# A four-stage conditioned block on one core: chunk 0's first steps placed beside attention's last and moved to VectorE, and other places for norms, turns and statistics among the gate and up layers

## The chip, the core and the metric
The kernel runs on one core of a Trainium2 chip. The metric is the device time of one execution in microseconds (us). Times before: median of three runs 780.13 us (779.83 to 782.85). The engines are TensorE (PE in the rows, PEld its weight loads), VectorE (DVE), ScalarE (ACT), GpSimd (POOL) and SyncE (SP), which issues all DMAs.

## The reference
Input `x` is 2 x 1024 tokens of 256 features, with a condition vector of 64 numbers per batch. Four blocks follow each other:

```python
# L0: attention and gated layer, both behind a conditioned RMS norm
x = x + a_alpha * attention(gamma * rms(x) + beta)          # 16 heads of 16, softmax over 1024 keys
x = x + f_alpha * ((silu(n @ gate.T) * (n @ hidden.T)) @ out.T + out_b)   # n = gamma2 * rms(x) + beta2
# L1: layer norm over the features, times weight, plus bias, plus tanh(condition), times weight, plus bias
# L2: RMS norm, up layer to 2 x 1024, h = val * gelu(gate), h rounded to 8 bits per token,
#     down layer with weights rounded to -1, 0, 1, plus the residual
# L3: x + relu(x @ Wd_b.T + bd) @ Wu_b.T + bu, with Wd_b, Wu_b generated from the condition
```

## The kernel before
Activations lie transposed: features on the 128 partitions (two halves, `k` or `f`), tokens along the free dimension, in four chunks of 512 tokens (`c` = 0 to 3; two per batch). Each full-precision product is three matmuls, on a high and a low part of both factors (`three`, L364 to L366). So each operand is first split: `*_hi` is the value rounded to the matmul's format, `*_lo` the rest.

**Attention** runs in 16 units (4 heads, 512 queries) of 8 key tiles: 128 steps `g`. A step on TensorE is `values(g)` (eight matmul rows of the trace, L1796), then `beside`: four scores (L1780), each with an exponential on ScalarE (L1140), and up to four half rows of maxima (L1735) which VectorE reduces (L1412). When no rows are left, `hold_row` (L1805) issues filler matmuls. `ROWLESS` of the changed kernel is the last step with such items beside it, 116. In step 119 TensorE also does the one-column matmul of `wsum` (L2032), which VectorE's `mean_down` (L1404, L1407) waits for; GpSimd's `make_ternary` (L954, L957, L960, three passes over 128 x 2048) waits for `mean_down`.

**After attention** all engines walk one list, `schedule()`. Each engine takes from each entry its own part, in the list's order, so the list is the program order of every engine. Its backbone is slots: G (one pair of gate and hidden products for one of 8 blocks, per chunk) and U (one pair of up products for one token tile and half). `ORDER` is G0 G1 G2 U0 G3 U1 U2 U3. Other steps are hung behind slots by the tables `NORM_AT`, `LAYER_AT`, `ADAPTER_AT` and `WAY_BACK`: the number is how many slots behind the start of the part (or tile) a step stands. The steps are:

- N1 (attention output times inverse denominators), N2 (`o4_hi`), N3 (`o4_lo`); W (output projection, two halves `f`), W1 (residual, VectorE, L1475), W2 (square, ScalarE, L1162).
- S (mean of squares on TensorE, L1886), S1 (root on ScalarE, L1203, with a table load), S2 (reciprocal on VectorE, L1480), SB (spread to all partitions, TensorE, L1895), S3 (product, VectorE, L1446), S4 (`n_hi` and the full value in `sq`, two ScalarE activations each, L1213, L1217), S5 (`n_lo`, VectorE, L1504). V, V1 ... and R, R1 ... are the same for the layer norm and the up layer's norm; M is the mean of the pair sum E2 (L1879), M1 its subtraction (L1483), M2 and V4 are squares.
- In G: silu (ScalarE, L1229), `gf` (VectorE, L1518); H: `g_hi` (ScalarE, L1235), `g_lo` (VectorE, L1524); O: output product. E, E1: scaled output (ScalarE, L1243) and residual (GpSimd, L1073).
- In U: gelu (L1250), `ht` (L1543). Q: the rounding, seven VectorE operations from L1553 to L1570; Q1 (ScalarE); T (turn on TensorE, copy on ScalarE), D (down product; scaled by ScalarE into `ytok`), Z (turn back, TensorE L1963, residual on VectorE L1577).
- X1, X2, L, L1, L2, Y, Y1: the adapter of block L3. L2 writes `dnf`, which is the buffer of E2's pair sum; it waits for the latest mean M ahead of it (`mean_read`).

The first 13 steps (N1 to S5 of chunk 0) are special: TensorE and ScalarE take them in the middle of attention, at places that `EARLY_AFTER` gives; VectorE takes them behind its last row of maxima. The PSUM banks 0 to 3 belong to the pairs, 4 and 5 to O; W, M, S, SB, T, D, Z and so on take banks 6 and 7 in turn (`misc`), and from `out_read` on 4 and 5 too. Each waits until the previous holder's reader is done. The chunks' `o_c` and `l_c` are loaded by SyncE (`load_chunk`), GpSimd multiplies them for chunks 1 to 3 (L1059).

Of the kernel before, what the change touches and what calls it, by code (L numbers as in the profile page):

```python
# [36 lines left out]
ALU = mybir.AluOpType  # L37
# [6 lines left out]
KD = D // P  # L44
# [35 lines left out]
NORM_AT = {1: (0, 1, 1, 3, 3, 4, 4, 5, 5, 5),  # L80
           2: (0, 0, 1, 3, 3, 4, 4, 5, 5, 5),
           3: (0, 0, 0, 1, 2, 3, 3, 4, 6, 6)}
# [6 lines left out]

ADAPTER = ("X1", "X2", "L L1 L2", "Y Y1")  # L90
ADAPTER_AT = {0: (1, 2, 2, 5),
# [4 lines left out]
WAY_BACK = {0: (2, 5, 6, 6),  # L96
# [97 lines left out]
def build(nc, x_in, cond_in, condw_in, condt_in, condb_in, vecs_in, w1_in, wo_in, ffn_in, up_in, down_in,  # L194
          hyp_in, wd_in, bdd_in, wu_in, bdu_in, ident_in, out):
    ctx = ExitStack()
    with ctx:
# [264 lines left out]
        plan = windows(items)  # L462
        seq = {item: n for n, item in enumerate(items)}
# [30 lines left out]
        def slot_of(quad):  # L494
# [5 lines left out]
        TAIL = STEPS - KT  # L500

        EARLY_AFTER = {TAIL - 2: [("N2", 0)], TAIL: [("W", 0)], TAIL + 1: [("W2", 0)],
                       TAIL + 2: [("S", 0)], TAIL + 3: [("S1", 0)], TAIL + 4: [("SB", 0)],
                       TAIL + 5: [("S4", 0)]}
# [79 lines left out]
        out_read = steps.index(("E1", NCH - 1))  # L584
# [34 lines left out]
        with nc.Block() as block:  # L619
# [464 lines left out]
            def _(act):  # L1084
# [86 lines left out]
                def take(st):  # L1171
# [33 lines left out]
                    elif kind in ("S4", "R4"):  # L1205
# [5 lines left out]
                        for k in range(KD):  # L1211
                            if kind == "S4":
                                nc.scalar.activation(  # L1213
                                    n_hi[:, n % 2, k], xn[:, k], ACT.Identity,
                                    bias=cv[:, FB, k, b:b + 1],
                                    scale=cv[:, FG, k, b:b + 1]).then_inc(n_hi_done, 1)
                                nc.scalar.activation(  # L1217
                                    sq[:, k], xn[:, k], ACT.Identity,
                                    bias=cv[:, FB, k, b:b + 1],
                                    scale=cv[:, FG, k, b:b + 1]).then_inc(hf_done, 1)  # L1220
                            else:
                                nc.scalar.activation(
                                    n_hi[:, n % 2, k], xn[:, k], ACT.Identity,
                                    scale=norm_s[:, k, b:b + 1]).then_inc(n_hi_done, 1)
# [108 lines left out]
                for m in range(JH * STEPS):  # L1333
# [13 lines left out]
                    if m % JH == 0:  # L1347
                        for st in EARLY_AFTER.get(m // JH - 1, ()):
                            if st[0] == "W2":
                                act.wait_ge(gen_step, 20)  # L1350
                            take(st)
# [6 lines left out]
            def _(dve):  # L1358
# [92 lines left out]
                def take(st):  # L1451
# [3 lines left out]
                    if kind == "N1" and not c:  # L1455
# [3 lines left out]
                                                ALU.mult).then_inc(onorm_done, 1)  # L1459
                    elif kind == "N3" and not c:  # L1460
                        dve.wait_ge(onorm_done, 1)
# [10 lines left out]
                    elif kind == "W1":  # L1472
                        for f in range(KD):
                            dve.wait_ge(w_ready, 2 * c + f + 1)
                            nc.vector.scalar_tensor_tensor(  # L1475
                                xc[:, f], ps[:, misc_bank(("W", c), f), :], cv[:, AA, f, b:b + 1],
                                xc[:, f], ALU.mult, ALU.add).then_inc(x1_done, 1)
                    elif kind in ("S2", "V2", "R2"):
# [165 lines left out]
            def _(pe):  # L1644
# [217 lines left out]
                def take(st):  # L1862
                    kind, c = st[0], st[1]
                    b = c // 2
                    if kind == "W":
# [5 lines left out]
                        for f in range(KD):  # L1871
                            fs = slice(f * P, (f + 1) * P)
                            three(pe, take_misc(st, f), [
# [151 lines left out]
                for g in range(STEPS):  # L2025
# [12 lines left out]
                    for st in EARLY_AFTER.get(g, ()):  # L2038
                        if st[0] == "W":
                            pe.wait_ge(tern_step, 1)  # L2040
                        take(st)
# [75 lines left out]
```

## Time and profile before
| | |
|---|---|
| median of three runs | 780.13 us (779.83 to 782.85) |
| the profiled execution's own time | 781.38 us |
| its span, first to last instruction | 779.6 us |
| mean granted TensorE clock | 0.979 |
| TensorE busy | 727.5 us (93%) |
| VectorE busy | 526.2 us (68%) |
| ScalarE busy | 498.6 us (64%) |
| GpSimd busy | 144.4 us (19%) |

Attention's last value matmul starts at 449.21 us, the first gate pair at 451.87. The busy shares are averages over stages. Matmul records overlap a little, and a record's duration is not its distance to the next; distances are taken between starts.

### The profile page before, as it was taken

The numbers are of one execution on the slowest core, as the hardware profiler recorded it, in microseconds if no ns is written. First come the engines' busy times: TensorE is split into PE (matmuls) and PEld (weight loads), VectorE is DVE, ScalarE is ACT, GpSimd is POOL, SyncE is SP. The second block draws the span as 40 slices with busy tenths as digits, with TensorE's granted clock in tenths as the row PEclk, the third lists the DMA queues.
The fourth block names the chain that finished last, engine by engine and source line by source line (L and its number), as shares of the span: only waits on it lengthen the run. The fifth ranks groups of instructions, "written<-read, shape, count | busy, mean of one in ns | idle before, by whom it ended". The sixth has DMA issues, their size and how long they took to land.

```text
span 779.6 us, 11621 instructions
## 1 busy us (share of the span) xinstructions
PE 727.5 (93%) x4194; PEld 429.0 (55%) x4194; DVE 526.2 (68%) x646; ACT 498.6 (64%) x852; POOL 144.4 (19%) x135
## 2 busy tenths in 40 slices
PE   7798999999999999999999799899998799989996
PEld 5665344434344443443433368687777577667784
DVE  4476778888988888898882124444655545777776
ACT  4563778778777777777777735346435644657654
POOL 5276102020111100000056245301120001100110
PEclk9999999999999999999999879999999999999999
DMA  5799592634627361430043014010000000000001
GB/s 168 174 305 285 184 274 89 139 90 138 142 79 218 101 144 36 145 63 12 12 127 77 0 42 141 1 55 1 1 0 1 0 1 1 28 1 2 28 1 54
DMA packets 43303, 65.43 MB, mean 84 GB/s; under 512 B 22664, under 2 KB 25480, under 8 KB 39624
## 3 DMA queue, kind: packets, MB, share of 16 engines
q1 hardware_dynamic: 43248, 64.71, 29.7%
q8 instruction: 33, 0.54, 0.3%
q14 instruction: 22, 0.18, 0.1%
HBM read 44.83 MB, written 19.53 MB: 83 GB/s over the span
## 4 chain that ended last, share of the span: by engine, by line
PE 76%; DVE 9%; ACT 6%; issue 4%; POOL 2%; DMA 2%; SPq 1%; DVEq 0%; ACTq 0%; POOLq 0%
PE ps L1780 18%; PE ps L1796 15%; PE ps L364 9%; PE ps L365 8%; PE ps L366 8%; PE ps L1735 8%; DVE neg_max L1412 2%; PE ps L1758 2%; PE ps L1895 1%; PE ps L1955 1%; ACT probs L1140 1%; DMA d_im<-qk_sb 1%; DVE amax L1553 1%; DMA k_st<-d_im 1%; DVE ht L1567 1%
## 5 line engine op out<-in xcount | busy, mean ns | idle before, releaser
L1412 DVE TENSOR_REDUCE neg_max<-ps 128x1 f32<-128x1024 f32 x256 | 300.9, 1218 | 61.5 <-PE ps L1735 61.1
L1140 ACT ACTIVATE probs<-ps 128x512 f32<-128x512 f32 x512 | 264.9, 604 | 67.5 <-PE ps L1780 67.4
L1780 PE MATMUL ps<-q_st,k_st 50*128 50x512 f32 x384 | 145.4, 453 | 7.8 <-ACT probs L1140 7.3
L1796 PE MATMUL ps<-probs,v_aug 128*17 128x512 f32 x1024 | 136.5, 605 | 0.7 <-ACT probs L1140 0.7
L1780 PEld LDWEIGHTS ps<-q_st,k_st 50*128 50x128 f32 x384 | 64.8, 185 | 118.4 <-ACT probs L1140 106.3
L1735 PE MATMUL ps<-k_st,q_st 48*128 48x512 f32 x384 | 117.1, 441 | 4.3 <-DMA k_st<-d_im 3.1
L1518 DVE TENSOR_TENSOR gf<-act_sb,ps 128x512 f32<-128x512 f32 x32 | 22.0, 686 | 71.2 <-ACT act_sb L1229 71.1
L1735 PEld LDWEIGHTS ps<-k_st,q_st 48*128 48x128 f32 x384 | 52.6, 186 | 18.1 <-DVE neg_max L1412 7.1
L364 PE MATMUL ps<-n_hi,ffn_hi 128*128 128x512 f32 x128 | 54.3, 424 | 0.8 <-issue 0.8
L364 PE MATMUL ps<-up_hi,n_hi 128*128 128x512 f32 x128 | 53.4, 417 | 0.3 <-DVE ht L1543 0.3
L365 PE MATMUL ps<-n_hi,ffn_lo 128*128 128x512 f32 x128 | 51.9, 405 | 0.0
L366 PE MATMUL ps<-n_lo,ffn_hi 128*128 128x512 f32 x128 | 51.7, 404 | 0.0
L366 PE MATMUL ps<-up_lo,n_hi 128*128 128x512 f32 x128 | 50.4, 394 | 0.0
L365 PE MATMUL ps<-up_hi,n_lo 128*128 128x512 f32 x128 | 50.3, 393 | 0.0
L1780 PE MATMUL ps<-q_spare,k_spare 50*128 50x512 f32 x128 | 47.9, 447 | 0.0
L1543 DVE TENSOR_TENSOR ht<-act_sb,ps 128x512 f32<-128x512 f32 x32 | 21.9, 684 | 37.0 <-ACT act_sb L1250 36.8
L1229 ACT ACTIVATE act_sb<-ps 128x512 f32<-128x512 f32 x32 | 19.1, 597 | 41.7 <-PE ps L366 41.6
L1735 PE MATMUL ps<-k_spare,q_spare 48*128 48x512 f32 x128 | 41.4, 438 | 0.0
L1780 PEld LDWEIGHTS ps<-q_spare,k_spare 50*128 50x128 f32 x128 | 21.6, 184 | 35.4 <-ACT probs L1140 33.3
L1250 ACT ACTIVATE act_sb<-ps 128x512 f32<-128x512 f32 x32 | 19.0, 594 | 31.5 <-PE ps L366 31.3
L923 POOL CAST ffn_hi<-unit_raw 128x768 fp32r<-128x768 f32 x8 | 6.6, 826 | 161.6 <-DMA unit_raw<-in_ffn 161.6
L1068 POOL TENSOR_TENSOR o_lo<-x_t,o_hi 128x1024 fp32r<-128x1024 f32 x3 | 7.2, 2397 | 150.3 <-ACT o_hi L1185 150.3
(196 smaller groups left out, 1173.7 us busy)
## 6 DMA issues: line engine op xcount, KB each, us to landing
hyp_w<-in_hyp SPq DMA_DIRECT2D x16, 1024.0 KB, 6.6
d_im<-qk_sb SPq DMA_DIRECT2D x24, 256.0 KB, 4.7
k_st<-d_im SPq DMA_DIRECT2D x12, 384.0 KB, 8.9
q_st<-d_im SPq DMA_DIRECT2D x10, 384.0 KB, 5.8
d_im<-qk_sb SPq DMA_DIRECT2D x24, 128.0 KB, 2.6
d_im<-qk_more SPq DMA_DIRECT2D x12, 256.0 KB, 4.0
unit_raw<-in_ffn SPq DMA_DIRECT2D x8, 384.0 KB, 4.3
x_t<-in_x SPq DMA_DIRECT2D x4, 512.0 KB, 5.3
```

What stands on the lines that cost most here:

```text
L364: nc.tensor.matmul(dst, w_hi, x_hi, start=start and i == 0, stop=False)
L365: nc.tensor.matmul(dst, w_lo, x_hi, start=False, stop=False)
L366: last = nc.tensor.matmul(dst, w_hi, x_lo, start=False, stop=stop and i == n - 1)
L1140: nc.scalar.activation(probs[:, score_slot(m)], ps[:, ST_BANK + m % 3, :], ACT.Exp, scale=SCALE).then_inc(exp_done, 1)
L1229: nc.scalar.activation(dst, src, ACT.Silu).then_inc(silu_done, 1)
L1250: nc.scalar.activation(dst, src, ACT.Gelu).then_inc(gelu_done, 1)
L1412: nc.vector.tensor_reduce(neg_max[:, u % 2, col:col + 1], ps[:, bank:bank + 2, :].rearrange("p h x -> p (h x)"), axis=AX.X, op=ALU.max, ne ...
L1518: nc.vector.tensor_tensor(gf[:, n % 2], act_sb[:, u], ps[:, 2 * u + 1, :], ALU.mult).then_inc(gf_done, 1)
L1543: nc.vector.tensor_tensor(ht[:, t % 2, cs(jj)], act_sb[:, u], ps[:, 2 * u, :], ALU.mult).then_inc(ht_done, 1)
L1735: last = nc.tensor.matmul(ps[:, max_bank(n) + half, :], q_st[slot][to, at:at + P], k_st[slot][to, (2 * half + p) * CH:(2 * half + p + 1) * ...
L1780: nc.tensor.matmul(ps[:, ST_BANK + m % 3, :], k_st[slot][to, key:key + P], q_st[slot][to, at:at + CH], start=True, stop=True).then_inc(st_ ...
L1796: last = nc.tensor.matmul(ps[32 * j:32 * j + HD + 1, AV_BANK, :], v_aug[:, quad // NQ * KT + kt, quad % NQ * JH + j, :], probs[:, score_sl ...
```

## The change
Chunk 0's early steps: on TensorE, W is taken in two halves behind steps 119 and 120 (before: both behind 120), S behind 123 (122), SB behind 125 (124). ScalarE keeps only S1, behind the first exponential of step 125 (124), and no longer does N2, the square and S4. VectorE does these: N2 as a copy, behind `mean_down`; the square as a product; S4 as a tensor_scalar with two per-partition scalars and, for chunk 0, a copy to `n_hi`. For chunks 1 to 3 VectorE makes the full value in S4 and ScalarE only `n_hi`. In the list, S4 and S5 of chunks 1 and 2 stand one slot later; the norm steps of chunk 3 one slot earlier with N1 to N3 ahead of the up layers; the layer norm and up norm steps of chunks 1, 2 and 3 stand elsewhere; Z of chunk 0 one slot later; the adapter of chunk 0 one slot later. Banks 4 and 5 come into turn for the others only behind V of chunk 2.

```diff
-           2: (0, 0, 1, 3, 3, 4, 4, 5, 5, 5),
-           3: (0, 0, 0, 1, 2, 3, 3, 4, 6, 6)}
+NORM_AT = {1: (0, 1, 1, 3, 3, 4, 4, 5, 6, 6),
+           2: (0, 0, 1, 3, 3, 4, 4, 5, 6, 6),
+           3: (-1, -1, -1, 0, 1, 2, 2, 4, 5, 5)}
...
-            1: (-2, -1, -1, 0, 0, 1, 2, 3, 3, 4, 5, 5),
-            2: (-1, 0, 0, 1, 1, 2, 2, 4, 4, 5, 5, 5),
-            3: (-1, 0, 1, 2, 2, 3, 4, 5, 5, 6, 6, 6)}
+            1: (-2, -1, -1, 1, 1, 2, 3, 4, 4, 5, 6, 6),
+            2: (-1, 0, 0, 1, 1, 2, 2, 4, 4, 6, 6, 6),
+            3: (-3, -1, 0, 1, 1, 2, 3, 4, 4, 6, 6, 6)}
...
-ADAPTER_AT = {0: (1, 2, 2, 5),
+ADAPTER_AT = {0: (2, 3, 3, 5),
...
-WAY_BACK = {0: (2, 5, 6, 6),
+WAY_BACK = {0: (2, 5, 6, 7),
...
-        EARLY_AFTER = {TAIL - 2: [("N2", 0)], TAIL: [("W", 0)], TAIL + 1: [("W2", 0)],
-                       TAIL + 2: [("S", 0)], TAIL + 3: [("S1", 0)], TAIL + 4: [("SB", 0)],
-                       TAIL + 5: [("S4", 0)]}
+        EARLY_PE = {ROWLESS + 3: ("W", 0, 0), ROWLESS + 4: ("W", 0, 1), ROWLESS + 7: ("S", 0),
+                    ROWLESS + 9: ("SB", 0)}
+        EARLY_ACT = {ROWLESS + 8: ("S1", 0)}
...
-        out_read = steps.index(("E1", NCH - 1))
+        out_read = steps.index(("V", 2))
...
-                                nc.scalar.activation(
-                                    sq[:, k], xn[:, k], ACT.Identity,
-                                    bias=cv[:, FB, k, b:b + 1],
-                                    scale=cv[:, FG, k, b:b + 1]).then_inc(hf_done, 1)
...
+                    elif kind == "N2" and not c:
+                        dve.wait_ge(onorm_done, 1)
+                        nc.vector.tensor_copy(o4_hi[:], o_c[:]).then_inc(o4_hi_done, 1)
...
+                    elif kind == "W2" and not c:
+                        dve.wait_ge(x1_done, KD)
+                        dve.wait_ge(gen_step, 20)
+                        nc.vector.tensor_tensor(sq[:], xc, xc, ALU.mult).then_inc(sq_done, 1)
+                    elif kind == "S4":
+                        for k in range(KD):
+                            nc.vector.tensor_scalar(sq[:, k], xn[:, k], cv[:, FG, k, b:b + 1],
+                                                    cv[:, FB, k, b:b + 1], ALU.mult,
+                                                    ALU.add).then_inc(hf_done, 1)
+                            if not c:
+                                dve.wait_ge(hf_done, k + 1)
+                                nc.vector.tensor_copy(n_hi[:, 0, k],
+                                                      sq[:, k]).then_inc(n_hi_done, 1)
...
-                        for f in range(KD):
+                        for f in st[2:] or range(KD):
...
-                    for st in EARLY_AFTER.get(g, ()):
-                        if st[0] == "W":
+                    if g in EARLY_PE:
+                        if EARLY_PE[g][0] == "W":
                             pe.wait_ge(tern_step, 1)
-                        take(st)
+                        take(EARLY_PE[g])
```

## Rows read from the trace of the kernel before

**Rows 1.** Windows of the core: stretch, length, busy of each engine, granted clock, DMA share, GB/s

```profile
451.87:457.12 5.25, 5.25 (x12) 4.15 (x13) 0.00 (x0) 0.00 (x0) 1.14 (x1) 0.50 0.13 32
578.07:612.81 34.74, 29.73 (x151) 22.62 (x149) 25.06 (x44) 16.00 (x21) 4.15 (x3) 0.95 0.00 1
591.00:600.00 9.00, 6.82 (x28) 5.58 (x27) 4.38 (x6) 2.94 (x5) 0.00 (x0) 0.81 0.01 2
660.00:725.00 65.00, 58.57 (x370) 45.72 (x369) 48.40 (x87) 41.04 (x53) 4.38 (x3) 1.00 0.03 9
```

**Rows 2.** Timeline of TensorE, end of attention: start, length, operation, idle before

```profile
409.83 1.05 PE L1796 MATMUL ps<-probs,v_aug 128*17 128x512 f32 x8
...
412.48 1.05 PE L1796 MATMUL ps<-probs,v_aug 128*17 128x512 f32 x8
...
418.33 1.05 PE L1796 MATMUL ps<-probs,v_aug 128*17 128x512 f32 x8
...
423.93 1.05 PE L1796 MATMUL ps<-probs,v_aug 128*17 128x512 f32 x8
...
427.88 1.05 PE L1796 MATMUL ps<-probs,v_aug 128*17 128x512 f32 x8
...
439.32 1.05 PE L1796 MATMUL ps<-probs,v_aug 128*17 128x512 f32 x8
...
444.15 0.79 PE L1780 MATMUL ps<-q_st,k_st 50*128 50x512 f32 x1 [3.34 <-ACT probs L1140]
...
445.83 1.91 PE L1796 MATMUL ps<-probs,v_aug 128*17 128x512 f32 x8
...
449.21 1.91 PE L1796 MATMUL ps<-probs,v_aug 128*17 128x512 f32 x8 [0.75 <-ACT probs L1140]
451.87 0.77 PE L364 MATMUL ps<-n_hi,ffn_hi 128*128 128x512 f32 x1 [0.75 <-issue]
```

**Rows 3.** Timeline of VectorE, end of attention

```profile
417.05 1.22 DVE L1463 TENSOR_TENSOR o_lo<-o_c,o_hi 128x1024 fp32r<-128x1024 f32 x1
...
439.43 1.22 DVE L1446 TENSOR_TENSOR xn<-x_t,ps 128x1024 f32<-128x1024 f32 x1 [6.22 <-PE ps L1895]
```

**Rows 4.** Timeline of ScalarE, end of attention

```profile
424.88 1.06 ACT L1162 ACTIVATE sq<-x_t 128x1024 f32<-128x1024 f32 x1 [3.89 <-DVE x_t L1475]
```

**Rows 5.** Timeline of GpSimd, end of attention

```profile
417.24 2.89 POOL L954 TENSOR_SCALAR down<-down,wmean 128x2048 f32<-128x2048 f32 x1 [6.58 <-DVE wmean L1407]
420.20 7.12 POOL L957 TENSOR_SCALAR down<-down 128x2048 f32<-128x2048 f32 x1
427.41 7.09 POOL L960 TENSOR_SCALAR tern<-down 128x2048 bf16<-128x2048 f32 x1
```

**Rows 6.** Timelines of VectorE and GpSimd at two places where both read SBUF

```profile
487.83 2.51 DVE L1524 TENSOR_TENSOR g_lo<-gf,g_hi 128x512 fp32r<-128x512 f32 x1
...
487.43 2.36 POOL L1059 TENSOR_TENSOR o_c<-o_c,l_c 128x1024 f32<-128x1024 f32 x1 [1.78 <-DMA l_c<-d_r]
...
581.47 1.67 DVE L1570 TENSOR_SCALAR ht<-ht 128x1024 f32<-128x1024 f32 x1
...
579.59 3.00 POOL L1073 TENSOR_TENSOR x_t<-x_t,up_raw 128x512 f32<-128x512 f32 x2 [0.37 <-ACT up_raw L1243]
```

**Rows 7.** Groups of VectorE by form: shapes, count, busy us, mean ns, idle before

```profile
L1570 DVE TENSOR_SCALAR ht<-ht 128x1024 f32<-128x1024 f32 x16 | 12.1, 755 | 0.6
...
L1377 DVE TENSOR_SCALAR hf<-xn,cv 128x512 f32<-128x512 f32 x4 | 1.9, 519 | 0.0
```

**Rows 8.** Waits of TensorE, 451 to 570 us: total us, times, longest

```profile
PE ps L364 <- DVE g_lo L1524: 4.0, 3, 2.4
```

**Rows 9.** Waits of TensorE, 570 to 660 us

```profile
PE ps L1963 <- ACT ytok L1271: 4.1, 4, 1.6
PE ps L1895 <- DVE std L1480: 2.2, 1, 2.2
PE ps L1886 <- ACT sq L1162: 2.1, 1, 2.1
```

More of the change, by code:

```diff
@@ L79 @@
 NORM = ("N1", "N2", "N3", "W W1", "W2", "S S1", "S2", "SB S3", "S4", "S5")
-NORM_AT = {1: (0, 1, 1, 3, 3, 4, 4, 5, 5, 5),
-           2: (0, 0, 1, 3, 3, 4, 4, 5, 5, 5),
-           3: (0, 0, 0, 1, 2, 3, 3, 4, 6, 6)}
+NORM_AT = {1: (0, 1, 1, 3, 3, 4, 4, 5, 6, 6),
+           2: (0, 0, 1, 3, 3, 4, 4, 5, 6, 6),
+           3: (-1, -1, -1, 0, 1, 2, 2, 4, 5, 5)}
 LAYER = ("E2", "M M1", "M2", "V V1", "V2", "VB V3", "V4", "R R1", "R2", "RB R3", "R4", "R5")
 LAYER_AT = {0: (-2, -1, -1, 0, 0, 1, 2, 3, 3, 4, 5, 5),
[3 rows of a table removed]
[3 rows of a table added]
 ADAPTER = ("X1", "X2", "L L1 L2", "Y Y1")
-ADAPTER_AT = {0: (1, 2, 2, 5),
+ADAPTER_AT = {0: (2, 3, 3, 5),
               1: (1, 2, 2, 3),
@@ L462, in build @@
         plan = windows(items)
+        ROWLESS = max(g for g in range(STEPS) if plan[g + 1])
         seq = {item: n for n, item in enumerate(items)}
@@ L499, in build @@
         EARLY = len(" ".join(NORM).split())
-        TAIL = STEPS - KT
-        EARLY_AFTER = {TAIL - 2: [("N2", 0)], TAIL: [("W", 0)], TAIL + 1: [("W2", 0)],
-                       TAIL + 2: [("S", 0)], TAIL + 3: [("S1", 0)], TAIL + 4: [("SB", 0)],
-                       TAIL + 5: [("S4", 0)]}
+        EARLY_PE = {ROWLESS + 3: ("W", 0, 0), ROWLESS + 4: ("W", 0, 1), ROWLESS + 7: ("S", 0),
+                    ROWLESS + 9: ("SB", 0)}
+        EARLY_ACT = {ROWLESS + 8: ("S1", 0)}
         ol_loaded, onorm_done = sem("ol_loaded"), sem("onorm_done")
@@ L1346, in _ @@
                         generated_out(after_score[m])
[L1347 to L1350, printed above, removed]
-                            take(st)
+                    if m % JH == 0 and m // JH - 1 in EARLY_ACT:
+                        take(EARLY_ACT[m // JH - 1])
                 sums_out(UNITS - 1)
@@ L1459, in take @@
                                                 ALU.mult).then_inc(onorm_done, 1)
+                    elif kind == "N2" and not c:
+                        dve.wait_ge(onorm_done, 1)
+                        nc.vector.tensor_copy(o4_hi[:], o_c[:]).then_inc(o4_hi_done, 1)
                     elif kind == "N3" and not c:
-                        dve.wait_ge(onorm_done, 1)
                         dve.wait_ge(o4_hi_done, 1)
@@ L1870, in take @@
                         pe.wait_ge(o4_lo_done, o4_n["N2", c] + 1)
-                        for f in range(KD):
+                        for f in st[2:] or range(KD):
                             fs = slice(f * P, (f + 1) * P)
-                            three(pe, take_misc(st, f), [
+                            three(pe, take_misc((kind, c), f), [
                                 (wo_hi[:, k, fs], wo_lo[:, k, fs], o4_hi[:, k], o4_lo[:, k])
@@ L2037, in _ @@
                            g >= rows_end)
-                    for st in EARLY_AFTER.get(g, ()):
-                        if st[0] == "W":
+                    if g in EARLY_PE:
+                        if EARLY_PE[g][0] == "W":
                             pe.wait_ge(tern_step, 1)
-                        take(st)
+                        take(EARLY_PE[g])
                 pe.wait_ge(exp_done, JH * STEPS)
```

## The prediction, made before the change was run

> **What bounds the kernel now.** I read the windows by stage first, then TensorE's timeline stage by stage, then the waits, and last the other engines' timelines where TensorE stood. In attention TensorE has no gap: one step (four scores, eight value matmuls, filler) takes 12.48 - 9.83 = 2.65 us [rows 2]. After attention it is busy about nine tenths of the time, and what is missing are named waits: 2.4 us once among the gate layers [rows 8], 4.1 + 2.2 + 2.1 us from chunk 0's up layers to chunk 3's gate layers [rows 9], and 65.00 - 58.57 = 6.4 us between 660 and 725 [rows 1]. Nothing but TensorE's order and its waits sets the end; the tail behind 725 is not touched. A second cost is the clock: behind the waits of 2 us and more the granted clock falls to its half level (1.2 of 2.4 GHz). 451.87 to 457.12 ran wholly at 0.50, and 591 to 600 had 0.81, so 38% of 9 us, 3.4 us, at half, which loses 1.7 us [rows 1]. Waits of up to 1.6 us show no such fall.
>
> **Chunk 0 beside attention.** From the values at 418.33 to the first gate matmul at 451.87 lie 33.5 us [rows 2]. Over the plain 2.65 us, step 120 carries W (5.60, so 2.95 more), step 121 ScalarE's square (27.88 - 23.93 - 2.65 = 1.3) [rows 2, 4] and step 125 ScalarE's four norm activations (45.83 - 39.32 - 2.65 = 3.9, with the 3.34 us gap of TensorE in it). Steps 122 to 124 carry S, the root with its two table loads and SB.
>
> *What goes.* The square and S4 leave ScalarE: 1.3 + 3.9 us. The step at 445.83 ran at half clock and took 3.38; one value block, one score, one exponential and their handovers at full clock are about 2.1, so 1.3 less. The first two gate pairs took 5.25 us at half level; they take 2.75 at full, 2.5 less. W's two halves cost TensorE the same 2.95 us in two steps, and S, the root and SB move by one step at equal cost.
>
> *What comes.* N2 goes from ScalarE, where it had long been done, to VectorE behind `mean_down`, so behind the matmul of `wsum` in step 119. That is where N3 stood: 417.05 [rows 3]. N2 is 128x1024 with one input in SBUF; the nearest row is the 128x1024 tensor_scalar at 0.69 usual (0.755 mean) [rows 7], the upper bound is the two-input form at 1.22 [rows 3]. I take 0.7, so N2 ends at 417.75. Meanwhile GpSimd wants its first `down` pass from 417.24 [rows 5]. Today N3 holds to 418.27 and this pass, listed at 2.89 us, ends at 420.13: 1.86 us of work behind N3. That two such operations exclude each other shows elsewhere: a g_lo that is 0.69 us alone took 2.51 us from 487.83 and ended 0.55 us behind GpSimd's product of 487.43 to 489.79 [rows 6]. And who has waited goes first: GpSimd's second add waited behind one VectorE operation, got in, and the next (581.47) took 1.67 instead of 0.69 us, until that add was through [rows 6]. So the pass runs from 417.75 to 419.6, N3 to 420.7, and W's first half starts at 420.85 where it could at 418.35: a wait of 2.5 us. If N3 gets in first, it is 0.7 us. The skill speaks against this edit too: the Trainium skill, "SBUF — State Buffer", section "Who interferes with whom", has VectorE's copies in their two-port mode, and its operations with two SBUF inputs, and GpSimd lock one shared port pair for a whole instruction, whoever is first. The trace agrees (2.51 for 0.69). By that rule the wait is 2.5; with a free port it would be 0.7 and the sum 1.8 smaller, before the clock.
> A gap of 2.5 us is long enough for the clock to fall, as that of 2.4 did: 3 us at half, 1.4 us lost. Both ends, 0 and 1.7, stay in the range.
> W2's square, two SBUF inputs, meets GpSimd's two 7.1 us passes [rows 5], which slide behind N3. It waits for the end of one. It is ready at about 427.3 or later, the first pass ends near 428, the second near 435; S stands at the end of step 123, near 434 to 436. I book 0.2 us, and up to 2 in the range.
> The last wait is before the gate layers. Behind SB, VectorE now does S3 (1.22), two tensor_scalar of 128x512 (0.52 each [rows 7]), two copies of that size (bounds 0.35, half of 0.69, and 0.69; I take 0.45) and S5 (two of 0.69 less overlap, 1.35): with handovers 4.75 us from SB's end. TensorE has two value blocks and a score there and ScalarE copies the last sums out: 2.1 + 1.8 = 3.9. So G stands 0.8 us more and the last interval stays at today's 2.66.
> Sum: -1.3 - 3.9 - 1.3 + 2.5 + 1.4 + 0.2 = -2.4, and -2.5 for the first gate pairs: **-4.9**. No DMA is moved; the last sums' store comes some 3 us earlier, and GpSimd's product for chunk 1 with it.
>
> **Chunks 1 and 2 among the gate layers.** Today S4 puts four activations (2.85 us) ahead of the silu and split of the running pair. g_lo then comes late enough to meet GpSimd's chunk 2 product and TensorE waits 2.4 us [rows 8] with about 1.4 us of clock behind it. Now S4 and S5 stand behind H, ScalarE has two activations only, and g_lo is made before the product starts. Behind it n_lo is what meets the product; its reader is the first matmul of chunk 1, one output block later: 1.2 us of wait. 3.8 - 1.2 = **-2.6**. At chunk 2 there is no product; the 0.5 us wait of that place (one of the three) goes: **-0.5**.
>
> **Chunk 0's up layers to chunk 3's gate layers.** Today the three waits [rows 9] and 0.6 us ahead of W sum to 9.0 us, and the clock loses 1.7 at each of the two of over 2 us: 12.4. The edits: N, W of chunk 3 a slot earlier, the square behind E, SB behind the next pair, Z a slot behind D, V and R of chunk 1 two slots and one later. TensorE's work in between is unchanged, so I follow VectorE. From 578.07 to 612.81 it is busy 25.06 of 34.74 us [rows 1]; S4 adds 2 x 0.52. Walking the new order with these durations I find SB free, Z free, and new waits: M for the pair sum 1.6, T for the bank that M still holds (xc_done) 1.6, D for ScalarE, whose square again stands ahead of the silu, 0.9, T for the bank of V 0.45, VB for Z's add 1.2, small ones 0.2. That is 6.0, no single one over 1.7, so without a fall of the clock. 12.4 - 6.0 = **-6.4**. It is my least certain term: bounds -2 (each removed wait comes back, one fall of the clock saved) and -9.
>
> **Chunks 2 and 3 of the layer norms.** L2 of chunk 0 moves behind E2 of chunk 2 and shares its buffer, so it now waits for M of chunk 2 and holds VectorE. V of chunk 2 no longer needs bank 4, which the scaled output must leave; it waits 1.0 for its square and Y then 1.35 for that bank, where today V waits 1.5. RB of chunk 2 (1.4 today) and the chain of chunk 3 stand one slot apart from their makers. Of 6.4 us I leave 4.6: **-1.8**, bounds +1 and -4.
>
> **Sum.** 4.9 + 2.6 + 0.5 + 6.4 + 1.8 = 16.2 us. The profiled execution took 781.38 us (span 779.6); 781.4 - 16.2 = 765.2. The median is 780.13, 1.25 lower, which gives 763.9. I predict **764.0**; for this mechanism alone 758 to 769.
>
> **Rivals.**
> *Port and clock cost nothing* (N3 goes first, or the clock holds): 1.8 to 3.3 us better, 760.5 to 762. For: N3 has no gap behind N2 but a handover. Against: the 1.67 at 581.47. With the up layers at their good end, 756. Chance 0.12.
> *VectorE becomes the bound in the up layers.* Its share there is 72% already and it takes over S4, which holds the running product back; if the removed waits come back at M, T, D and VB with one of 2 us or more, that region gives 2 instead of 6.4 and the next one nothing: 770.2. For: four of my new waits are there. Against: ScalarE gives back 2 x 0.7 us per chunk. Chance 0.17.
> *The waits only move*: the tail's gain is eaten at W, and the rest comes back: 776 to 784. Chance 0.06.
> *Slower: the clock stays low through the tail.* The gap ahead of W opens at 418.4; if the half level then lasts to the gate layers, as it did from about 443.5 to 457, a step's TensorE work goes from 2.65 to some 4.9 us. Six steps lose 13.5 and W, S and SB 4, which is more than the 16.2. It decides where the half level lasts over 30 us. Against it: behind 490.49 full clock was back in about 4 us of dense work, and the steps are dense. Chance 0.05, time 781 to 790.
>
> **How the numbers follow.** Forecast 0.60. Range: from 756 (the first rival with the good bounds) to 772 (the third case of the up layers with the square's 2 us); it leaves out 0.11 of the last two, and about 0.06 of the others beyond the ends. 0.5% is 3.9 us, about what a measurement here tells from no change: faster means under 776.2. Faster 0.60 + 0.12 + 0.17 = 0.89, same 0.06, slower 0.05.
>
> **What would show it.** In the tail: N2 near 417.05 at 0.7 us, GpSimd's first pass ending before N3, a gap of TensorE near 2.5 us ahead of the first half of W and half clock behind it; no gap of 3.3 us near S4; gate pairs at full clock from the start, near 449. Among the gate layers: no wait of g_lo at chunk 1, one of about 1.2 us at the first pair of chunk 1. In the up layers: no wait at SB or Z, waits at M and T of chunk 1. The forecast is wrong if the span in front of the first gate pair is not 2 to 3 us shorter, or if waits of over 2 us remain from 570 to 660.

## The result, and the profile of the changed kernel

The changed kernel takes 772.03 us (median of 6 runs, 769.94 to 777.75), the kernel before 781.49 beside it (6 runs, 779.54 to 785.83): ratio 0.9887, 95% interval 0.9853 to 0.9921. So the change gains 9.5 us, and 16.2 were forecast; 772.03 stands at the upper end of the forecast's range, 772. The profiled execution took 773.25 us with a span of 771.4.

Two spans of single executions don't show this well. Up to step 119's value matmuls both kernels run the same instructions but for ScalarE's N2, and yet that point came anywhere from 414.62 to 424.44 us in the fourteen profiles of this study. So I split each profile at TensorE instructions that both kernels have, and compare pieces. "Step 119" is the start of its value matmuls (one step ahead of the 418.33 of [rows 2]), G.0 is the first gate pair of chunk 0, U.1 the first up pair of chunk 1, and so on (G.3 lies between U.0 and U.1). Each number is the mean of two profiles of that kernel:

| Piece | Before, us | After, us | Difference | Forecast |
|---|---|---|---|---|
| Step 119 to G.0 | 36.4 | 34.0 | -2.4 | -2.4 |
| First two pairs of G.0 | 7.8 | 7.3 | -0.6 | -2.5 |
| Third pair of G.0 to G.2 | 71.0 | 67.5 | -3.5 | -3.1 |
| G.2 to U.0 | 38.0 | 38.0 | 0 | 0 |
| U.0 to U.1 | 84.4 | 76.9 | -7.5 | -6.4 |
| U.1 to U.3 | 76.4 | 77.5 | +1.0 | -1.8 |
| U.3 to the end | 48.3 | 50.2 | +1.9 | 0 |
| Sum | 362.5 | 351.3 | -11.2 | -16.2 |

What is missing lies in three pieces: the first gate pairs (1.9), U.1 to U.3 (2.8) and the last (1.9), while the two pieces of greatest gain give 1.5 more than forecast.

The kernel before differs between its two profiles in two of these pieces: the first gate pairs take 8.28 and 7.38, and the third pair to G.2 72.24 and 69.82. The second profile has no g_lo wait of 2.4 us (its longest is 1.2) and no fall of the clock among the gate layers.

First the tail of attention. Timelines of the changed kernel's VectorE, GpSimd and TensorE, in order of time (start, length, operation, idle before):

```profile
421.79 0.67 DVE L1454 CAST o_hi<-o_c 128x1024 fp32r<-128x1024 f32 x1
421.98 2.32 POOL L953 TENSOR_SCALAR down<-down,wmean 128x2048 f32<-128x2048 f32 x1 [6.29 <-DVE wmean L1399]
422.50 2.88 DVE L1457 TENSOR_TENSOR o_lo<-o_c,o_hi 128x1024 fp32r<-128x1024 f32 x1
425.52 0.47 PE L364 MATMUL ps<-o_hi,wo_hi 128*128 128x512 f32 x1 [2.36 <-DVE o_lo L1457]
427.16 1.91 PE L1803 MATMUL ps<-probs,v_aug 128*17 128x512 f32 x8
432.43 7.09 POOL L959 TENSOR_SCALAR tern<-down 128x2048 bf16<-128x2048 f32 x1
433.46 4.55 DVE L1475 TENSOR_TENSOR sq<-x_t 128x1024 f32<-128x1024 f32 x1
444.18 0.49 PE L1787 MATMUL ps<-q_st,k_st 50*128 50x512 f32 x1 [1.70 <-ACT probs L1139]
453.95 0.53 PE L364 MATMUL ps<-n_hi,ffn_hi 128*128 128x512 f32 x1 [1.36 <-DVE n_lo L1511]
```

N2 takes 0.67, GpSimd's pass asks for the port 0.19 us into it, N3 takes 2.88 where it took 1.22 [rows 3], and W waits 2.36. The wait of 3.34 for ScalarE's activations [rows 2] is gone. The 1.70 at 444.18 is the wait for the root's table loads, which the kernel before has too, at 434.19:

```profile
434.19 0.49 PE L1780 MATMUL ps<-q_st,k_st 50*128 50x512 f32 x1 [1.69 <-ACT probs L1140]
```

Ahead of the gate layers 1.36 us are waited where 0.75 were. The square takes 4.55 beside GpSimd's pass, and nobody waits for it.

Windows of the changed kernel (stretch, length, busy of each engine, granted clock, DMA share, GB/s):

```profile
425.00:431.00 6.00, 5.48 (x23) 2.57 (x23) 1.39 (x3) 1.11 (x3) 6.00 (x1) 0.72 0.67 117
444.18:450.18 6.00, 5.96 (x38) 2.75 (x38) 0.76 (x1) 4.46 (x9) 0.00 (x0) 1.00 0.00 0
453.95:461.34 7.39, 7.30 (x24) 5.54 (x24) 0.69 (x1) 1.93 (x3) 3.09 (x3) 0.77 0.10 23
588.00:600.00 12.00, 10.25 (x54) 7.55 (x52) 11.62 (x25) 6.65 (x9) 0.00 (x0) 1.00 0.00 0
720.00:724.00 4.00, 4.00 (x12) 3.12 (x11) 3.86 (x10) 0.00 (x0) 0.00 (x0) 0.57 0.01 4
```

The clock falls behind the 2.36 us ahead of W (0.72), holds behind the 1.70, and falls again behind the 1.36 (0.77 over the first two gate pairs, where [rows 1] has 0.50 for the first of them). In the up layers of chunk 0, where [rows 1] has 0.81, it is 1.00. At 720 there is a new fall.

The waits of TensorE in the changed kernel from 453 to 570 us, from 570 to 662 and from 640 to its end (total, times, longest), the answers to [rows 8, 9]:

```profile
PE ps L364 <- DVE n_lo L1511: 1.4, 1, 1.4
PE ps L364 <- DVE g_lo L1531: 1.1, 1, 1.1
```

```profile
PE ps L1886 <- DVE sqs L1541: 1.4, 1, 1.4
...
PE ps L1954 <- DVE x_t L1490: 0.9, 1, 0.9
PE ps L1902 <- DVE x_t L1584: 0.9, 1, 0.9
PE ps L1962 <- DVE x_t L1584: 0.6, 1, 0.6
```

```profile
PE ps L364 <- DVE dn_lo L1595: 2.4, 3, 1.8
PE ps L1985 <- POOL o_lo L1067: 1.6, 1, 1.6
...
PE ps L364 <- ACT up_raw L1238: 1.2, 1, 1.2
...
PE ps L1902 <- DVE std L1487: 0.9, 1, 0.9
...
PE ps L1893 <- ACT sq L1161: 0.6, 1, 0.6
```

In the first two stages the long waits are gone, and no new one reaches 2 us. The third has two waits that the forecast doesn't have: 1.6 for o_lo of chunk 1's adapter and 1.8 for dn_lo behind it.

### The profile page after: what moved, and what is told of

Its sections match the earlier page's. It is cut to its first block, busy times and chain, and to the rows that moved or that the text cites. A ratio compares the mean times of both kernels' runs of the same rounds, so it can differ in the third digit from the quotient of the medians.

```text
span 771.4 us, 11622 instructions
## 1 busy us (share of the span) xinstructions
PE 728.4 (94%) x4194; PEld 429.0 (56%) x4194; DVE 540.6 (70%) x658; ACT 489.6 (63%) x840; POOL 145.6 (19%) x135
## 4 chain that ended last, share of the span: by engine, by line
PE 76%; DVE 10%; issue 4%; ACT 4%; DMA 3%; POOL 2%; SPq 0%; DVEq 0%; ACTq 0%; POOLq 0%
PE ps L1787 18%; PE ps L1803 16%; PE ps L364 9%; PE ps L366 8%; PE ps L365 8%; PE ps L1742 8%; DVE neg_max L1404 2%; PE ps L1765 2%; DVE amax L1560 1%; PE ps L1962 1%; PE ps L1902 1%; DMA q_st<-max_parts 1%; DVE ht L1574 1%; DVE ht L1550 1%; DMA d_im<-qk_sb 1%
## 5 line engine op out<-in xcount | busy, mean ns | idle before, releaser
L1803 PE MATMUL ps<-probs,v_aug 128*17 128x512 f32 x1024 | 138.4, 613 | 0.7 <-ACT probs L1139 0.7
L1742 PE MATMUL ps<-k_st,q_st 48*128 48x512 f32 x384 | 119.7, 451 | 4.3 <-DMA k_st<-d_im 3.4
L1742 PEld LDWEIGHTS ps<-k_st,q_st 48*128 48x128 f32 x384 | 54.4, 190 | 17.8 <-DVE neg_max L1404 6.5
L1803 PEld LDWEIGHTS ps<-probs,v_aug 128*17 128x17 f32 x1024 | 17.2, 95 | 32.7 <-issue 18.9
```

The source lines that it names most:

```text
L1742: last = nc.tensor.matmul(ps[:, max_bank(n) + half, :], q_st[slot][to, at:at + P], k_st[slot][to, (2 * half + p) * CH:(2 * half + p + 1) * ...
L1803: last = nc.tensor.matmul(ps[32 * j:32 * j + HD + 1, AV_BANK, :], v_aug[:, quad // NQ * KT + kt, quad % NQ * JH + j, :], probs[:, score_sl ...
```

## The experiments

Kernels that ran together share their runs of the kernel before: 781.95 us (25 runs) beside the first four, 783.36 (7) beside the next four, 780.66 (11) beside the last four.

**Both kernels once more.**

> The kernel before, unchanged, profiled once more. Theory 'the head varies': up to step 119 of attention nothing was edited, yet the changed kernel's profile reaches step 119 4.7 us later (420.11 against 415.37). If this is the landing of transfers differing from execution to execution, this profile's step 119 starts anywhere from 414 to 421, and the part from step 119 to the end stays within 1.5 us of 364.2. Rival 'the edit delays the head' (code layout, placement): step 119 stays within 0.5 us of 415.4. Ratio to the kernel before 1.000.

> The changed kernel once more. Head theory: its step 119 starts anywhere from 414 to 421 again, the part from there to the end stays within 2 us of 351.3, and the ratio comes out at 0.980 to 0.989. Rival (the edit delays the head): step 119 near 420 again. Second question: the gap of 1.08 + 1.47 us near the end was followed by half clock in the changed kernel's profile (756 to 764), not in that of before. If chance, it can be missing here, which gives 1.3 us.

The kernel before against itself: 1.0005 (0.9971 to 1.0039), span 783.6. The changed kernel: 770.92 us, ratio 0.9839 (0.9776 to 0.9903), span 769.6. From step 119 to the end the profiles give 360.74 and 351.30 us, 364.23 and 351.29 in the first pair. So this part repeats within 0.1 us for the changed kernel and within 3.5 for the one before.

**The tail alone.** Only chunk 0's first steps are changed; the lists of places, the bank's rule and S4 of the other chunks stay as before.

```diff
+                    elif kind == "S4" and not c:
```

> Only chunk 0's early steps are changed (W in halves, S and SB a step later, N2, the square and S4 of chunk 0 on VectorE); all lists, the bank rule and S4 of chunks 1 to 3 as before. My sum: 2.7 us less from step 119 to the first gate matmul with the wait of 2.4 us ahead of W in it, and 1 us less on the first gate pairs: 3.5 us, ratio 0.9955. Rival: the wait and its clock eat the gain: 1.000.

779.74 us, ratio 0.9967 (0.9927 to 1.0007). Step 119 to G.0 33.80 us, first gate pairs 7.40, as in the changed kernel (33.84, 7.39); all behind them as before, with the waits of [rows 9] there again (4.1, 2.2, 2.1).

**The lists alone.** The lists, the bank's rule and S4 of chunks 1 to 3, and chunk 0's first steps as before.

```diff
+                    elif kind == "S4" and c:
...
-        out_read = steps.index(("E1", NCH - 1))
+        out_read = steps.index(("V", 2))
```

> Only the lists, the bank rule and the full value of S4 on VectorE for chunks 1 to 3; chunk 0's early steps as before. From the two profiles: gate layers 4.8 less, chunk 0's up layers to chunk 3's gate layers 8.3 less, next part 0.8 more, end 2.9 more: 9.4 us less, ratio 0.988. If what was lost at the end hangs on the phase that the front gives it, then less is lost here and the ratio is 0.984. Tail and lists add up: 3.5 + 9.4 = 12.9.

773.35 us, ratio 0.9884 (0.9845 to 0.9923). Step 119 to G.0 36.51 and 8.28 as before; U.0 to U.1 76.90, U.1 to U.3 77.02. The two halves add up: 0.33% and 1.16% against the 1.1% and 1.6% of the two measurements of the whole. The lists are most of the gain. They alone take U.1 to U.3 from 76.4 to 77.0; the changed kernel has 77.2 and 77.7.

**N2 and N3 ahead of the mean.** On VectorE the splits go ahead of `mean_down`, whose result starts GpSimd's pass.

```diff
-                    if st == ("N1", 0):
+                    if st == ("N3", 0):
                         mean_down()
-                    elif st == ("N3", 0):
                         invert(QUADS - 2)
```

> The changed kernel, with VectorE's order turned: N1, N2, N3, and only then mean_down, so that N2 and N3 are through before GpSimd's passes over the down weights start. Port theory: N3 takes 1.2 us (2.9 in the changed kernel), TensorE's wait of 2.4 us ahead of W's first half goes, and the half clock behind it; from step 119 to the first gate matmul 34.0 becomes 30.5. Rival: the wait belongs to mean_down and its matmul in step 119, not to the port; then W still waits about 0.7 us or more behind that step.

766.65 us, ratio 0.9788 (0.9725 to 0.9851); step 119 to G.0 30.15. Timelines of this kernel (VectorE, GpSimd, TensorE):

```profile
421.96 1.23 DVE L1457 TENSOR_TENSOR o_lo<-o_c,o_hi 128x1024 fp32r<-128x1024 f32 x1
426.30 1.97 POOL L953 TENSOR_SCALAR down<-down,wmean 128x2048 f32<-128x2048 f32 x1 [6.21 <-DVE wmean L1399]
427.40 0.50 PE L364 MATMUL ps<-o_hi,wo_hi 128*128 128x512 f32 x1
428.36 7.12 POOL L956 TENSOR_SCALAR down<-down 128x2048 f32<-128x2048 f32 x1
428.98 1.05 PE L1802 MATMUL ps<-probs,v_aug 128*17 128x512 f32 x8
434.10 1.23 DVE L1475 TENSOR_TENSOR sq<-x_t 128x1024 f32<-128x1024 f32 x1
```

W's first half has no wait, the values behind it run at full clock, and the pass itself takes 1.97, not 2.32. The edit takes away 3.7 to 4.0 us, the wait of 2.36 and the half level behind it, for which the forecast booked 2.5 + 1.4. It removes two things at once, though: N3 no longer meets the pass (1.23 for 2.88), and N2 and N3 no longer stand behind `mean_down`, which waits for step 119 (at 424.44 here, when N3 is done). The rows divide the wait: 1.66 of the 2.36 is N3's longer time, and 0.7 its place behind `mean_down`. What the fall of the clock hangs on is not divided.

The square is as short as alone here (1.23), although it lies wholly within the listed time of GpSimd's second pass (428.36 to 435.48).

**The gap ahead of the gate layers filled.** Three matmuls of 128x256 into a free bank.

```diff
+                for _ in range(3):
+                    nc.tensor.matmul(ps[:, MAX_BANK, 0:2 * P], mean_w[:],
+                                     sel[:, 0:2].rearrange("p g x -> p (g x)"),
+                                     start=True, stop=True)
                 pe.wait_ge(exp_done, JH * STEPS)
```

> The changed kernel with three matmuls of 128x256 on constants behind the last value matmuls, into a bank that nothing uses then, in the 1.4 us gap ahead of the gate layers. Gap theory: the half clock on the first gate pairs comes from this gap; with it filled the first two pairs take 5.6 us instead of 7.1 to 7.4. Rival: it comes from the whole sparse tail (the table loads, single scores); the first two pairs stay over 7 us.

774.9 us, ratio 0.9896 (0.9825 to 0.9968). First the window of its first two gate pairs, then the windows around the first pair of chunk 1:

```profile
458.02:463.85 5.83, 5.73 (x26) 4.40 (x25) 0.69 (x1) 1.95 (x3) 1.97 (x1) 1.00 0.14 32
```

```profile
492.00:496.00 4.00, 1.93 (x9) 1.33 (x8) 4.00 (x5) 1.11 (x2) 1.88 (x1) 1.00 0.00 0
496.00:500.00 4.00, 4.00 (x12) 3.10 (x12) 0.56 (x1) 0.00 (x0) 0.00 (x0) 0.57 0.00 0
```

At full clock the two pairs take 5.83. That is 2.45 less than in the kernel before's first profile, from which the 2.5 was forecast, and 1.55 less than in its second. So the size was right for a clock that holds. That the filler is what held it, this run does not show. The kernel with X2 on VectorE (below) has the same tail without a filler and waits 1.35 us ahead of G, and yet its first two gate pairs ran at full clock:

```profile
451.58:457.38 5.80, 5.70 (x25) 4.41 (x25) 0.69 (x1) 1.95 (x3) 1.96 (x1) 1.00 0.14 31
```

Its clock had fallen behind the 1.70 instead. Of the nine profiles with the new order in the tail and no filler, three ran these pairs at full clock (5.8 us) and six did not (7.1 to 7.4); of the two with the filler both did.

The saving was lost again. The other six pairs of G.0 took 31.66 instead of 29.14, with the wait ahead of G.1 in them, and G.1 39.80 instead of 38.32. Timelines of VectorE, GpSimd and TensorE there, of this kernel and then of the changed one:

```profile
489.98 4.18 DVE L1478 TENSOR_SCALAR sq<-xn,cv 128x512 f32<-128x512 f32 x2
491.49 2.38 POOL L1058 TENSOR_TENSOR o_c<-o_c,l_c 128x1024 f32<-128x1024 f32 x1 [0.27 <-DMA l_c<-d_r]
494.08 1.28 DVE L1511 TENSOR_TENSOR n_lo<-sq,n_hi 128x512 fp32r<-128x512 f32 x2
495.51 0.47 PE L364 MATMUL ps<-n_hi,ffn_hi 128*128 128x512 f32 x1 [2.07 <-DVE n_lo L1511]
```

```profile
487.15 1.98 DVE L1478 TENSOR_SCALAR sq<-xn,cv 128x512 f32<-128x512 f32 x2
489.05 1.28 DVE L1511 TENSOR_TENSOR n_lo<-sq,n_hi 128x512 fp32r<-128x512 f32 x2
490.26 2.40 POOL L1058 TENSOR_TENSOR o_c<-o_c,l_c 128x1024 f32<-128x1024 f32 x1 [1.87 <-DMA l_c<-d_r]
490.85 2.35 DVE L1531 TENSOR_TENSOR g_lo<-gf,g_hi 128x512 fp32r<-128x512 f32 x1
```

Here a wait stands ahead of chunk 1, 2.07 us with the clock behind it, where the forecast had 1.2. The forecast let GpSimd's product meet n_lo. What it meets is the instruction ahead of n_lo, VectorE's full value in S4 (4.18 for 1.98), and n_lo, undisturbed at 1.28, comes late by it. In the changed kernel the product, which goes when its data has landed, comes as n_lo ends and holds g_lo (2.35 for 0.69), which is not waited for. Which VectorE instruction it meets is a matter of 1 to 2 us between a DMA and TensorE's progress.

**The adapter of chunk 1 a slot later.**

```diff
-              1: (1, 2, 2, 3),
+              1: (1, 2, 3, 4),
```

> The changed kernel with the adapter of chunk 1 one slot later on TensorE (L behind the next up pair, Y one later too); X1 and GpSimd's X2 stand where they were. Theory 'cover gone': TensorE's waits for o_lo (1.6) and dn_lo (1.8) go, as the removed wait of SB no longer hides them, and the half clock behind them: from the first up pair of chunk 1 to that of chunk 3 77.5 becomes 74.5, and the end 50.2 becomes 48.5. VectorE's rounding still takes 2.7 us instead of 0.7 beside GpSimd. Rival 'VectorE is the bound there': the waits appear at the next product, at most 1 us gained.

770.84 us, ratio 0.9861 (0.9803 to 0.9918). U.1 to U.3 falls to 74.27, the wait for o_lo is gone. Behind it there is a wait of 2.3 for n_hi ahead of U.3, one of 1.6 for dn_lo, and the last piece takes 50.9: from U.1 to the end 125.1 instead of 127.7. But the 127.7 has two falls of the clock in its last piece and the 125.1 has none before the last microsecond. The kernel with N2 and N3 first has the changed kernel's lists and no such fall there either, and its last piece takes 47.5; with the changed kernel's 77.2 up to U.3 that makes 124.8. So the edit moves the waits and is not shown to gain: the rival, at most 1 us, fits. This kernel's tail, with the instructions of the changed one, took 36.21 + 7.39 us instead of 33.84 + 7.39. Its window behind the same gap of 1.70 us that the changed kernel has at 444.18:

```profile
442.25:448.25 6.00, 6.00 (x27) 3.35 (x28) 0.00 (x0) 4.54 (x9) 0.00 (x0) 0.67 0.00 0
```

**X2 of chunk 1 on VectorE.**

```diff
-                    elif kind == "X2" and c < NCH - 1:
+                    elif kind == "X2" and c not in (1, NCH - 1):
```

> The changed kernel with X2 of chunk 1 on VectorE (1.2 us there) instead of GpSimd (2.4 us, holding the port against the rounding of Q, 2.7 instead of 0.7). Port theory: VectorE is 0.8 us better off on balance and the waits for o_lo and dn_lo shrink together from 3.4 to about 2; 1 to 2 us in this part, more if the clock then holds. Rival 'VectorE is the bound there': nothing is gained, since it has 1.2 us more to do ahead of the norm's product.

771.0 us, ratio 0.9877 (0.9808 to 0.9945). U.1 to U.3 rises to 81.18: the split takes 1.22 us, and L waits 5.2 for it. It stands behind the norm of chunk 3 in VectorE's order, as this stretch of VectorE's timeline shows:

```profile
710.41 1.41 DVE L1515 SCALAR_TENSOR_TENSOR n_lo<-xn,norm_s,n_hi 128x512 fp32r<-128x512 f32 x2 [0.86 <-ACT n_hi L1217]
711.74 1.22 DVE L1463 TENSOR_TENSOR o_lo<-x_t,o_hi 128x1024 fp32r<-128x1024 f32 x1
```

The port is free (the rounding L1577 takes 0.69), and that doesn't help: the edit trades a collision for a place in a queue.

**Chunk 3's layer norm at its old places.**

```diff
-            3: (-3, -1, 0, 1, 1, 2, 3, 4, 4, 6, 6, 6)}
+            3: (-1, 0, 1, 2, 2, 3, 4, 5, 5, 6, 6, 6)}
```

> The changed kernel with the places of chunk 3's layer norm as before. Segment from chunk 1's first up pair to chunk 3's: 77.2 and 77.7 us in the changed kernel, 76.4 in the one before. Theory A: in the kernel before, TensorE's waits at V (0.9) and VB (1.1) of chunk 3 covered GpSimd's split of the adapter input of chunk 1 (2.4 us); without them L waits 1.6 and Y 1.8. With the places back the waits at V and VB are there again, L waits nothing, Y about 0.8, and the segment takes 76.0 to 76.5. Theory B: the waits at L and Y come from the adapter's and the other chunks' places; then they stay at 1.6 and 1.8 and the two come on top: 78.5 to 79.5. Whole time by A within 1.5 us of the changed kernel, by B 1 to 2 us longer.

769.93 us, ratio 0.987 (0.9827 to 0.9913). From U.1 to the end 124.5, which is 3.2 less than the changed kernel's 127.7. Timelines of VectorE, GpSimd and TensorE, the changed kernel first, then this one:

```profile
710.41 2.79 POOL L1067 TENSOR_TENSOR o_lo<-x_t,o_hi 128x1024 fp32r<-128x1024 f32 x1 [52.95 <-ACT o_hi L1184]
711.03 2.73 DVE L1577 TENSOR_SCALAR ht<-ht 128x1024 f32<-128x1024 f32 x1
713.26 0.72 PE L1985 MATMUL ps<-o_lo,wd_hi 128*128 128x512 f32 x2 [1.59 <-POOL o_lo L1067]
714.28 1.21 DVE L1438 TENSOR_TENSOR xn<-x_t,ps 128x1024 f32<-128x1024 f32 x1
718.45 0.69 DVE L1595 TENSOR_TENSOR dn_lo<-sqs,dn_hi 128x512 fp32r<-128x512 f32 x1
719.20 0.51 PE L364 MATMUL ps<-dn_hi,wu_hi 128*128 128x512 f32 x1 [1.79 <-DVE dn_lo L1595]
```

```profile
703.52 0.67 PE L1893 MATMUL ps<-sq,mean_w 128*32 128x128 f32 x16 [0.94 <-ACT sq L1161]
707.43 0.69 DVE L1577 TENSOR_SCALAR ht<-ht 128x1024 f32<-128x1024 f32 x1
708.50 2.37 POOL L1067 TENSOR_TENSOR o_lo<-x_t,o_hi 128x1024 fp32r<-128x1024 f32 x1 [54.26 <-ACT o_hi L1184]
709.13 1.13 PE L1902 MATMUL ps<-std,sel 128*128 128x128 f32 x8 [1.12 <-DVE std L1487]
711.02 0.63 PE L1985 MATMUL ps<-o_lo,wd_hi 128*128 128x512 f32 x2
715.90 0.50 PE L364 MATMUL ps<-dn_hi,wu_hi 128*128 128x512 f32 x1 [0.86 <-DVE dn_lo L1595]
```

Theory A holds for the waits. (The two waits of chunk 3 that the expectation calls V and VB are those of the same chain's second half, R and RB, the norm ahead of the up layer.) With the old places R waits 0.94 and RB 1.12, GpSimd's split lies behind VectorE's rounding, L doesn't wait and Y waits 0.86. With the new ones the two waits are gone, the split and the rounding meet, the rounding takes 2.73 instead of 0.69, and the norm and dn_lo come late by as much. U.1 to U.3 took 76.95, 0.5 more than expected, since a wait of 1.0 for n_hi comes on top.

The edit is not shown to gain time by this. With the new places the piece took 77.24 and 77.71 in the changed kernel, and 77.02 with the lists alone and 76.99 with the filler: the waits that come back are as long as those that go. What the last piece saves (47.5 instead of 50.2) goes with the clock: 0.93 from 720 to 771 in the changed kernel, 1.00 from 716 to 764 here. And the clock is not shown to be this edit's doing. The kernel with the lists alone has the same two waits (1.60 and 1.79) and kept full clock behind them:

```profile
717.28:723.28 6.00, 6.00 (x30) 4.83 (x31) 5.86 (x12) 1.74 (x3) 0.00 (x0) 1.00 0.07 26
```

So did the one with the filler and the one with N2 and N3 first.

**The edits together.** N2 and N3 first and the adapter later; the same with the filler; the same with chunk 3's old places.

> The changed kernel with both single edits: on VectorE the splits N2 and N3 of chunk 0 ahead of the mean's part of the down pass, and step L of chunk 1 (with Y) a slot later. If the two gains are independent: 30.2 us from step 119's values to the first gate pair (33.8 and 34.2 in the changed kernel) and 74.3 from chunk 1's to chunk 3's first up pair (77.2, 77.7), so 3.8 and, after what Y gives back behind it, 0.5 to 2.5: 764.5 to 767. Rival: the second gives all back behind chunk 3's first up pair, and the kernel is level with the one with the first edit alone (766.7).

> As the one before, and with the three matmuls of 128x256 in TensorE's gap ahead of the first gate pair. Theory A, phase: with the fill alone the first gate pairs took 5.83 us (7.1 to 7.4 without), but VectorE's values for chunk 1 then met GpSimd's product (two activations' worth of work took 4.18 us, not 1.98), TensorE waited 2.1 and ran at half clock behind it. The product comes when its data has landed, the gate layers when TensorE gets there; here TensorE comes another 4 us earlier against the same data, so n_lo of chunk 1 is done ahead of the product or meets it by chance. If it is ahead: the whole is 1.3 to 1.6 shorter than the kernel with two edits. If it meets it: 1.5 to 2.5 longer, with a wait of 1 to 2 us at chunk 1's first pair. Theory B, the fill itself costs what it saves: level with the kernel with two edits and no wait at chunk 1's first pair.

> The kernel with two edits, with chunk 3's layer norm at its old places. Theory A: L is a slot later already, so nothing needs the cover of the waits at V and VB, and their return costs up to 2 us; 1 to 2 us longer than the kernel with two edits. Theory B: the wait for the last step of the norm of chunk 3 ahead of its first up pair (2.3 us, seen with L a slot later) goes or shrinks with it, and the two are level.

| Kernel | Median, us | Ratio (interval) | Step 119 to G.0 | First gate pairs | U.1 to the end |
|---|---|---|---|---|---|
| Two edits | 765.36 | 0.9805 (0.9771 to 0.9839) | 30.17 | 7.40 | 125.1 |
| With filler | 767.11 | 0.9832 (0.9796 to 0.9868) | 30.17 | 5.78 | 126.7 |
| With old places | 765.96 | 0.9786 (0.9750 to 0.9822) | 31.35 | 5.81 | 125.0 |

All three beat the kernel before, and they are not told apart; the kernel with only N2 and N3 first (0.9788) belongs with them. Against the changed kernel the intervals overlap in part (0.9853 to 0.9921 and 0.9776 to 0.9903 there, up to 0.9868 here); what is clearly theirs is the tail, 30 to 31 us for 34. The last row's 31.35 has a fall of the clock behind the 1.70, and the filler row's 126.7 has one among the up layers.

With the filler the gate pairs take 5.78 for 7.40, but the kernel in the last row has 5.81 without one. There is no wait at chunk 1's first pair (the other six pairs of G.0 take 29.15). There VectorE's work is undisturbed (n_lo 1.28 from 482.27) although GpSimd's product is listed from 482.16; the product takes 3.66 instead of 2.4, so it was the one that waited. The median is not lower for the filler.

## Why the prediction was wrong

The direction and most of the mechanism held; the size was over by 5 us in the pieces that I could compare, and the time came out 8 us above the forecast. Neither of the two signs that it named for being wrong appeared: the span ahead of the gate pairs is 2.4 shorter, and no wait of over 2 us is left from 570 to 660. The misses lie in other places. By its own steps:

**The tail, -2.4: right, 2.4 measured.** W waits 2.36 (2.5 forecast), the clock falls behind it, N3 stands behind GpSimd's pass and ends 2.9 us behind N2 (3.0 forecast), and the square takes longer without harm. The Trainium skill, "SBUF — State Buffer", section "Who interferes with whom", has one shared port pair that is locked for a whole instruction. The trace agrees at N3: 2.88 for 1.22, and 1.23 when the pass starts later. It does not agree at the square, and there the measurement decides. The square ended at 438.01, 1.5 us ahead of the end of the pass that it met (432.43 to 439.52; the same in all seven profiles with this order), and with N2 and N3 first it ran within a pass and took 1.23. So the forecast's "It waits for the end of one" did not come so, as far as GpSimd's listed times can be trusted.

Which of the two goes first is not settled by who has waited. At N3 the pass, waiting since 421.98, went ahead. In the kernel with the two edits and the filler the product had waited since 482.16, and n_lo went ahead.

**The first gate pairs, -2.5: wrong, 0.6 measured.** This is the first step that failed: "Waits of up to 1.6 us show no such fall" was read from one profile, and I carried it to the end of attention. There a wait of 1.36 us is followed by 0.77. At full clock the pairs take 5.8, which is the 2.5 forecast (the row of 5.25 us holds the first pair alone, not two; the size is the same, as the second ran at full clock). Two things were missed. The low clock comes and goes between executions of the same instructions: the kernel before had 8.28 and 7.38 here, so against its second profile only 1.6 could be gained. And behind the new wait ahead of G, 0.6 us longer than before (0.8 forecast), the clock fell in five of seven profiles. Why it held in two stays open.

**Chunks 1 and 2 of the gate layers, -3.1: 3.5 measured, in part by luck.** The 3.5 is the mean of 4.7 against the kernel before's first profile and 2.3 against its second, which has no wait of 2.4 us and no fall there. The remaining wait of 1.2 did not come in the changed kernel; in the kernel with the filler one of 2.07 came. That a collision is taken away holds; that there is one depends on a phase which I took as fixed.

**Chunk 0's up layers, -6.4: right, 7.5 measured.** The forecast's waits came at M (1.4 for 1.6), T behind it (0.9 for 1.6), D (0.6 for 0.9) and VB (0.9 for 1.2), all a little shorter and 3.9 in sum for 6.0, and the clock holds at 1.00. The gain is 8.3 against the kernel before's first profile and 6.7 against its second, which has one fall of the clock in this piece where the first has two. (The tables move V and R of chunk 1 by one slot each, not by two and one as the prediction says.) The term that I called my least certain held.

**Layer norms of chunks 2 and 3, -1.8: wrong, +1.0 measured.** This is the second step that failed. The wait at chunk 3's R and RB (0.94 and 1.12 in the kernel with the old places) went as forecast, V of chunk 2 waits 0.6 for 1.0, and the 1.35 at the scaled output's bank came as 1.2. A wait of 0.9 at VB of chunk 3 I did not have. And I booked the removed waits as gain without asking what they covered. They covered GpSimd's 2.4 us split for chunk 1's adapter and kept it off VectorE's rounding. With them gone L waits 1.6 and Y 1.8 instead of 0.8, so the waits of this piece sum to 7.1 us where the kernel before has 6.9 and the forecast left 4.6 of 6.4. "The waits only move", the rival with 0.06, is what happened here. How the piece comes to be 1.0 longer is shown for 0.3 of it.

**"The tail behind 725 is not touched": its instructions, yes, its time, no.** It took 1.9 more. Without a fall of the clock ahead of its last two microseconds the piece takes 47.5 with either kernel's lists (the kernel before's first profile, and the kernel with N2 and N3 first, which has the changed lists). Each fall costs some 1.5 us, and the changed kernel's profiles have two of them, at 720 and 758. The first stands behind Y's wait of 1.8, but three kernels with the same wait had no fall there, so it is not the change's by itself. The second is at waits that both kernels have. How much of the 1.9 is the change's I can't settle.

**The rest** between 11.2 by pieces and 9.5 by medians is within the intervals: 0.9887 has 0.9853 to 0.9921, some 2.7 us each way, and the second measurement gave 0.9839. Another 1.4 of the 8 us is the base: the kernel before has 781.49 beside the changed one, and the forecast started from 780.13. Of the rivals none was it as a whole: VectorE did not become the bound in the up layers of chunk 0, though that rival's 770.2 is the nearest to 772.03, and the clock did not stay low through the tail.

## What to carry to other kernels

A wait that you remove may have been covering something: list what other engines do during it, and see which of their transfers and shared-port operations will now lie under the next instruction that counts. Where two engines get in each other's way, decide the order in the program (here two splits ahead of the result that starts GpSimd: some 3.8 us for moving three lines), and don't leave it to a phase that a DMA sets. Before you credit an edit with a clock that held, look whether it also held without the edit. And where executions of the same instructions differ by up to 10 us, compare pieces between common instructions, not spans.

## What the runs showed of the hardware that I had not expected

The clock behind a gap is not decided by the gap's length. With the same instruction order, the gap of 1.70 us ahead of the last steps of attention was followed by a granted clock of 1.00 in the changed kernel and by 0.67 over 6 us in the one with the later adapter; where it held there, it fell at the 1.36 us ahead of G in the changed kernel and in the one with the tail alone. Where it had fallen behind the 1.70, it held ahead of G in two kernels and fell again in one. Step 119 to the end of the first two gate pairs took 40.9 to 43.6 us over the six profiles that have exactly this tail.

An operation of VectorE that is 0.69 us alone took 2.73 and one of 1.22 took 2.88 when they met a GpSimd operation of 2.3 to 2.4 us, and GpSimd's own went from 2.37 to 2.79 in the same meeting, so both sides pay. Yet the square of 1.23 us ran without loss wholly inside a pass listed at 7.12, near its end: two operations that overlap in the listed times need not be in each other's way.
